# Depthwise convolution moved from TensorE to ScalarE, GpSimd and VectorE for most of the chunks

**Trace summary.** The page is one execution under the profiler, slowest core; times in us unless marked ns, Lnnn a source line. Parts: engine busy times, 40 slices in busy tenths (PEclk is TensorE's granted clock), DMA queues, the critical chain, the costliest instruction groups (busy, mean ns, idle before and its releaser), DMA issues. The chain is left out here.

```text
span 2396.4 us, 46031 instructions; the slowest of 8 cores (2378.1 to 2396.4 us)
## 1 busy us (share of the span) xinstructions
PE 2129.4 (89%) x16194; PEld 1213.7 (51%) x16194; DVE 1271.6 (53%) x2270; ACT 908.9 (38%) x1066; POOL 850.5 (35%) x1185
## 2 busy tenths in 40 slices
PE   4998797988888989997748699999999999999998
PEld 1444354544443445444325456666666666666643
DVE  2327375574473627154447674655647374655653
ACT  1445466766633557788415311111111111111100
POOL 3321202110121211253725364554637364554610
PEclk9999999998999999998769899999999999999999
DMA  8413435456224313138465301001010101100001
GB/s 166 91 32 98 106 104 112 136 98 150 79 89 32 78 17 83 8 111 139 133 79 160 119 1 49 27 27 49 27 49 1 49 27 41 36 27 27 27 27 45
DMA packets 94820, 165.31 MB, mean 69 GB/s; under 512 B 17544, under 2 KB 42248, under 8 KB 94600
## 3 DMA queue, kind: packets, MB, share of 16 engines
q1 hardware_dynamic: 90520, 153.87, 26.2%
q0 software_dynamic: 2304, 8.39, 2.2%
q10 hardware_dynamic: 1776, 0.09, 0.0%
HBM read 137.14 MB, written 33.58 MB: 71 GB/s over the span
## 5 line engine op out<-in xcount | busy, mean ns | idle before, releaser
L913 ACT ACTIVATE a_pt<-a_lp,a_cb 128x1024 bf16<-128x1024 f32 (+3 forms) x640 | 614.4, 987 | 371.6 <-PE a_lp L741 200.1
L1518 POOL TENSOR_SCALAR f_dg<-c_idb,h_c 128x128 bf16<-128x128 bf16 x768 | 564.2, 749 | 518.7 <-PE f_hp L1428 474.7
L1469 PE MATMUL f_op<-f_w2q,f_hq 128*128 128x512 fp8e4 x2048 | 490.8, 382 | 19.0 <-DVE f_hq L1615 9.8
L1499 ACT ACTIVATE f_h<-f_hp,h_c 128x512 bf16<-128x512 f32 x240 | 165.1, 688 | 825.5 <-PE f_hp L1428 825.5
L1416 PE MATMUL f_hp<-h_x,h_w 128*128 128x257 bf16 x1920 | 449.6, 276 | 27.4 <-PEq L614 19.3
L1418 PE MATMUL f_hp<-h_x,h_w 128*128 128x257 bf16 x1920 | 450.8, 278 | 0.0
L1547 DVE TENSOR_TENSOR f_h<-f_hp,h_c 128x514 bf16<-128x514 f32 x240 | 166.0, 692 | 380.6 <-PE f_hp L1418 380.6
L1469 PEld LDWEIGHTS f_op<-f_w2q,f_hq 128*128 128x128 bf16 x2048 | 198.8, 98 | 272.4 <-issue 45.9
L784 PE MATMUL a_fp<-h_c,h_w 128*128 128x512 bf16 x1024 | 270.1, 388 | 32.8 <-ACT a_k L923 13.1
L759 PEld LDWEIGHTS a_av<-a_v,a_pt 128*128 128x128 bf16 x4352 | 208.1, 99 | 167.2 <-issue 92.2
L759 PE MATMUL a_av<-a_v,a_pt 128*128 128x65 bf16 x4352 | 246.0, 197 | 38.4 <-DVE a_at L1108 28.9
(11 more groups left out here) (123 smaller groups left out, 1907.1 us busy)
## 6 DMA issues: line engine op xcount, KB each, us to landing
a_ws<-w SPq DMA_DIRECT2D x192, 256.0 KB
a_xf<-x SPq DMA_DIRECT2D x64, 512.0 KB, 4.1
f_wst<-w SPq DMA_DIRECT2D x32, 512.0 KB, 4.7
out<-f_ob SPq DMA_DIRECT2D x32, 512.0 KB, 3.0
h_x<-xq_s SPq DMA_DIRECT2D x8, 1028.0 KB, 7.7
x_s<-a_x SPq DMA_DIRECT2D x32, 256.0 KB, 2.3
xq_s<-a_xt SPq DMA_DIRECT2D x16, 512.0 KB, 10.5
f_x<-x_s SPq DMA_DIRECT2D x32, 256.0 KB, 3.7
```

Source lines behind the costliest of these rows:

```text
L913: act.activation(ptil[:, (st % 4) * 1024:(st % 4 + 1) * 1024].rearrange("p (h q) -> p h q", h=2)[:, :, o:512], Lps[:, (st % 2) * 1024:(st ...
L1469: h = pe.matmul(ops[:, bank * 512:(bank + 1) * 512], hq[:, hc * 512 + v * 128:hc * 512 + (v + 1) * 128], w2q[:, hc * 1024 + oh * 512:hc * ...
L1499: act.activation(Hb2[:, (C % HB2N) * 512:(C % HB2N + 1) * 512], place(C)[0][:, place(C)[1]:place(C)[1] + 512], AF.Silu, bias=cb_t[:, C % 3 ...
L1518: h = gp.tensor_scalar(dgb[:, (C % 3) * 384 + j * 128:(C % 3) * 384 + (j + 1) * 128], ident_bf[:, :], cw_t[:, j * 32 + hc:j * 32 + hc + 1] ...
```

**Old kernel.**

| | value |
|---|---|
| median of three runs | 2398.92 us |
| profiled execution, its own time | 2397.9 us |
| its span, slowest core | 2396.4 us (cores 2378.1 to 2396.4) |
| mean granted TensorE clock | 0.963 to 0.968 |
| PE / DVE / ACT / POOL busy | 89% / 53% / 38% / 35% |
| 1100 to 1300 us: PE, DVE, ACT, POOL busy; clock | 126.99, 97.83, 87.02, 90.72 of 200 us; 0.81 |
| 1800 to 2000 us: the same | 199.11, 124.41, 32.33, 117.36 of 200 us; 1.00 |

**Computes.**

```python
def act_quant(x):
    scale = 127.0 / jnp.clip(jnp.max(jnp.abs(x), axis=-1, keepdims=True), 1e-05)
    return jnp.clip(jnp.round(x * scale), -128, 127) / scale
def bit_linear(x, w):            # weight_quant: ternary w, one scale
    return jnp.einsum('bsd,hd->bsh', act_quant(x), weight_quant(w))
h = bit_linear(x, w1)                                    # 1024 -> 4096
h = depthwise_conv1d(h.transpose(0, 2, 1), conv_w, conv_b)   # 3 taps along the sequence
h = jax.nn.silu(h.transpose(0, 2, 1))
return bit_linear(h, w2)                                 # 4096 -> 1024

x = x + attn(layernorm(x))
x = x + ffn(layernorm(x))
```

**Patch.** From chunk 44 (the 45th) on no matmul does the convolution. ScalarE multiplies the evicted chunk by the first and by the second tap, shifted by one column, into two float32 buffers; GpSimd adds the two; VectorE multiplies the third shift by its tap and adds that sum; ScalarE applies SiLU to the result. The float32 buffers (two sets of three) and two more chunk buffers lie in `wst`. TensorE may start chunk G when chunk G - 2 is evicted, not when it has gone through SiLU; GpSimd builds no more diagonals. The lag of w2 behind w1 grows from 38 to 40 steps, and quantisation, maxima, the scale's steps, residual loads and stores move two steps later. The first 44 chunks are computed as before.

```diff
--- before.py
+++ after.py
@@ -1276,8 +1276,10 @@
 
     NTL = nseq * NCT
     NG = NTL * 32
-    LAG = 38
-    HB2N = 38
+    LAG = 40
+    HB2N = 40
+
+    OFF = 44
 
     w2_unit_step = [2 + (i * 40) // 32 for i in range(32)]
 
@@ -1301,6 +1303,9 @@
     S2b = fsb("f_s2", [128, 512], F32)
     sm = fsb("f_sm", [128, 16], F32)
     g2c = fsb("f_g2", [128, 8], F32)
+
+    taps = wst[:, 0:3072]
+    Hbx = wst[:, 3072:4096].bitcast(BF16)
     hps = es_f.enter_context(nc.psum_tensor("f_hp", [128, 2048], F32))
     ops = es_f.enter_context(nc.psum_tensor("f_op", [128, 2048], F32))
 
@@ -1315,6 +1320,9 @@
     dg_ready = sem("dg_ready")
     conv_ps = sem("conv_ps")
     silu_out = sem("silu_out")
+    tap_out = sem("tap_out")
+    tap_half = sem("tap_half")
+    tap_sum = sem("tap_sum")
     mx_acc = sem("mx_acc")
     mx_ready = sem("mx_ready")
     mx_ps = sem("mx_ps")
@@ -1333,6 +1341,15 @@
         if G < 32 and G % 4 >= 2:
             return ops, (G % 2) * 1024
         return hps, (G % 2) * 1024
+
+    def chunk(G):
+
+        if G < OFF or G % 4 < 2:
+            return Hbq, (G % 2) * 514
+        return Hbx, (G % 2) * 514
+
+    def tap(C, j):
+        return taps[:, (C % 2) * 1536 + j * 512:(C % 2) * 1536 + (j + 1) * 512]
 
     with nc.Block() as block:
         @block.sync
@@ -1386,11 +1403,11 @@
                         load_unit(u + 4)
                 if hc == 5 and T + 1 < NTL:
                     load_tile(T + 1)
-                P = (G - 46) // 16
-                if G >= 46 and (G - 46) % 16 == 0 and P < 2 * NTL:
+                P = (G - 48) // 16
+                if G >= 48 and (G - 48) % 16 == 0 and P < 2 * NTL:
                     load_x2(P)
-                P = (G - 54) // 16
-                if G >= 54 and (G - 54) % 16 == 0 and P < 2 * NTL:
+                P = (G - 56) // 16
+                if G >= 56 and (G - 56) % 16 == 0 and P < 2 * NTL:
                     store_out(P)
             sync.wait_ge(out_stored[0], 32 * NTL)
             sync.wait_ge(out_stored[1], 32 * NTL)
@@ -1403,13 +1420,15 @@
                 xo = (T % 2) * 4112
                 if hc == 0:
                     pe.wait_ge(xt_loaded[T % 2], 16 * (T // 2 + 1))
-                if G >= 34:
+                if G >= OFF + 2:
+                    pe.wait_ge(h_ready, G - 1)
+                elif G >= 34:
                     pe.wait_ge(silu_out, G - 1)
                 elif G >= 4:
                     pe.wait_ge(silu_out, G - 3)
-                if hc == 3 and T >= 1:
+                if hc == 5 and T >= 1:
                     pe.wait_ge(mx_used, T)
-                if hc == 4 and T >= 1:
+                if hc == 6 and T >= 1:
                     pe.wait_ge(s2_ready, T)
                 for fc in range(8):
                     wsl = w1q[:, hc * 1024 + fc * 128:hc * 1024 + (fc + 1) * 128]
@@ -1434,6 +1453,7 @@
             def max_turn(T, par):
                 po = par * 1024 + 512
                 pe.wait_ge(mx_ready, T + 1)
+                pe.wait_ge(h_ready, min(32 * T + 36, NG))
                 for b in range(4):
                     h = pe.transpose(hps[:, po + b * 128:po + (b + 1) * 128],
                                      hsc[:, b * 128:(b + 1) * 128], ident_f32[:, :])
@@ -1442,6 +1462,7 @@
             def spread_s2(T, par):
                 po = par * 1024 + 512
                 pe.wait_ge(s2_diag, T + 1)
+                pe.wait_ge(h_ready, min(32 * T + 37, NG))
                 for b in range(4):
                     h = pe.matmul(hps[:, po + b * 128:po + (b + 1) * 128], ones_sq[:, :],
                                   hsc[:, 512 + b * 128:512 + (b + 1) * 128],
@@ -1476,11 +1497,11 @@
                 T, hc = divmod(G, 32)
                 if G < NG:
                     w1_chunk(G)
-                if 1 <= G <= NG:
+                if 1 <= G <= OFF:
                     conv(G - 1)
-                if hc == 2 and 1 <= T <= NTL:
+                if hc == 4 and 1 <= T <= NTL:
                     max_turn(T - 1, (G - 1) % 2)
-                if hc == 3 and 1 <= T <= NTL:
+                if hc == 5 and 1 <= T <= NTL:
                     spread_s2(T - 1, (G - 1) % 2)
                 if G >= LAG:
                     w2_unit(G - LAG)
@@ -1492,19 +1513,37 @@
                 sl = wst[:, (u % 4) * 1024:(u % 4 + 1) * 1024]
                 act.activation(sl, sl, AF.Identity, scale=sw[:, 1:2], bias=magic_bc[:, 0:1]).then_inc(wu_scaled, 1)
 
+            def products(C):
+                buf, o = chunk(C)
+                act.wait_ge(h_ready, C + 1)
+                if C < OFF + 2:
+                    act.wait_ge(wu_ready, 32)
+                else:
+                    act.wait_ge(silu_out, C - 1)
+                for j in range(2):
+                    act.mul(tap(C, j), buf[:, o + j:o + j + 512],
+                            cw_t[:, j * 32 + C % 32:j * 32 + C % 32 + 1]).then_inc(tap_out, 1)
+
             def silu(C):
-                act.wait_ge(conv_ps, C + 1)
+                if C < OFF:
+                    act.wait_ge(conv_ps, C + 1)
+                else:
+                    act.wait_ge(tap_sum, C - OFF + 1)
                 if C >= HB2N:
                     act.wait_ge(hs_ready, (C - HB2N) // 2 + 1)
                 act.activation(Hb2[:, (C % HB2N) * 512:(C % HB2N + 1) * 512],
-                               place(C)[0][:, place(C)[1]:place(C)[1] + 512],
+                               place(C)[0][:, place(C)[1]:place(C)[1] + 512] if C < OFF else tap(C, 2),
                                AF.Silu, bias=cb_t[:, C % 32:C % 32 + 1]).then_inc(silu_out, 1)
 
             act.wait_ge(fc_loaded, 48)
             act.wait_ge(magic_set, 1)
-            for G in range(NG + 1):
-                if G >= 1:
+            for G in range(NG + 2):
+                if OFF <= G - 1 < NG:
+                    products(G - 1)
+                if 1 <= G <= OFF:
                     silu(G - 1)
+                elif G >= OFF + 2:
+                    silu(G - 2)
                 for u in w2_units_of(G):
                     scale_unit(u)
 
@@ -1520,12 +1559,18 @@
                                          ALU.mult, ALU.mult)
                 h.then_inc(dg_ready, 1)
 
+            def tap_sums(C):
+                gp.wait_ge(tap_out, 2 * (C - OFF) + 2)
+                gp.tensor_tensor(tap(C, 0), tap(C, 0), tap(C, 1), ALU.add).then_inc(tap_half, 1)
+
             gp.wait_ge(cw_scaled, 1)
             dg_build(0)
             dg_build(1)
             for G in range(NG):
-                if G + 2 < NG:
+                if G + 2 < OFF:
                     dg_build(G + 2)
+                if G >= OFF:
+                    tap_sums(G)
 
         @block.vector
         def _(ve):
@@ -1542,13 +1587,24 @@
                 ve.wait_ge(w1_ps, G + 1)
                 if hc == 0:
                     ve.wait_ge(g1_loaded[T % 2], 16 * (T // 2 + 1))
-                if G >= 2:
+                if 2 <= G < OFF + 2:
                     ve.wait_ge(conv_ps, G - 1)
+                elif OFF <= G < OFF + 4:
+                    ve.wait_ge(wu_ready, 32)
+                elif G >= OFF + 4:
+                    ve.wait_ge(tap_sum, G - 3 - OFF)
+                buf, o = chunk(G)
                 ve.tensor_mul(
-                    Hbq[:, (G % 2) * 514:(G % 2) * 514 + 514].rearrange("p (b c) -> p b c", b=2),
+                    buf[:, o:o + 514].rearrange("p (b c) -> p b c", b=2),
                     bass.AP(place(G)[0][:, :].tensor, place(G)[1], [[2048, 128], [512, 2], [1, 257]]),
                     G1t[:, (T % 2) * 514:(T % 2 + 1) * 514].rearrange(
                         "p (b c) -> p b c", b=2)).then_inc(h_ready, 1)
+
+            def last_tap(C):
+                buf, o = chunk(C)
+                ve.wait_ge(tap_half, C - OFF + 1)
+                ve.scalar_tensor_tensor(tap(C, 2), buf[:, o + 2:o + 514], cw_t[:, 64 + C % 32:65 + C % 32],
+                                        tap(C, 0), ALU.mult, ALU.add).then_inc(tap_sum, 1)
 
             def pair(C):
                 return Hb2[:, (C % HB2N) * 512:(C % HB2N) * 512 + 1024]
@@ -1637,24 +1693,26 @@
             ve.tensor_scalar(cw_t[:, :], cw_t[:, :], mw[:, 0:1], None, ALU.mult).then_inc(cw_scaled, 1)
             for G in range(NG + LAG + 1):
                 T, hc = divmod(G, 32)
-                P = (G - 54) // 16
-                if G >= 54 and (G - 54) % 16 == 0 and P < 2 * NTL:
+                P = (G - 56) // 16
+                if G >= 56 and (G - 56) % 16 == 0 and P < 2 * NTL:
                     finals(P)
                 if G < NG:
                     h_evict(G)
+                if OFF <= G - 1 < NG:
+                    last_tap(G - 1)
                 for u in w2_units_of(G):
                     round_unit(u)
-                q = 16 * (T - 1) + hc - 5
-                quant = T >= 1 and 5 <= hc < 21 and T <= NTL
+                q = 16 * (T - 1) + hc - 7
+                quant = T >= 1 and 7 <= hc < 23 and T <= NTL
                 if quant:
                     quant_scale(q)
```

(10 more changed lines are left out.)

**Outcome.** The kernel now needs 1.1% more time.

The kernel after takes 2427.24 us, median of four runs (2422.4 to 2430.22), beside 2401.05 us for the kernel before in its four. The ratio is 1.0111 (95% interval 1.0075 to 1.0147): 26 us slower, where 96 us faster was forecast. Some executions of every kernel run slower with a lower granted clock on one die; ratios here are formed without them.

The account below looks back on a forecast made before the run. TensorE was taken to set the pace, with VectorE the limit in quantising chunks. 138 us saved, less 34 given back and 8 for late GpSimd sums, is 96; 2399 - 96 = 2303 us, range 2268 to 2345.

Parts of the forecast that it names:

- TensorE's share: From chunk 45 to 256, three 512-column matmuls a chunk leave TensorE: 0.65 us a chunk, 138 us, all on the path.
- VectorE's own work: Where VectorE also quantises, two chunks with the added pass take it 7.7 us against TensorE's 7.06.
- The limit: In quantising chunks VectorE, not TensorE, sets the pace, by 0.3 us a chunk.
- the sum on GpSimd "fits": In each chunk GpSimd's one sum, 1.04 us, replaces three diagonal builds and fits into the 3.53 us chunk.
- What was set aside for contention: 8 us for late GpSimd sums, held up during VectorE's maxima and rounding and then delaying the third tap.
- how far long and short steps even out: VectorE's two-chunk total gives 0.3 us a chunk over 16 chunks of 6.6 tiles: 34 us given back.
- The rival that was named: In quantising chunks TensorE idles and its clock falls near 0.81: over 100 us, ending near 2430; slower had chance 0.06.

**Why the prediction was wrong.**

The forecast was 2303 us (range 2268 to 2345), 96 us faster; the change made the kernel 26 us slower, 2427.24 against 2401.05 us.

**The main cause.** In the half of each tile's steps in which VectorE also quantises the tile before, GpSimd's sum of two float32 operands of 512 columns holds VectorE back by 0.8 to 1.1 us a chunk. While it runs, a maximum takes 1.75 us instead of 0.68, a rounding 1.50 instead of 0.69, a 4-column instruction 1.22 instead of 0.20. Two quantising chunks carry 1.07 + 0.81 = 1.88 us of it, on the engine that the change had just made the limit; from 1330 us on VectorE's running maxima and roundings were busy for 101 us more than before (131.3 instead of 73.8 us, and 131.4 instead of 88.1). With the sum cut from 512 to 16 columns and all else kept, the ratio to the kernel before fell from 1.0111 to 0.9794, which is 76 us. The third tap never had to wait for the sum for more than 1.2 us in all, so it is the hold and not the sum's latency. The Trainium skill, page SBUF - State Buffer, section "SBUF: two separate sides", has a rule that fits: VectorE and GpSimd share a pair of ports under an exclusive lock, for VectorE's instructions in a two-port mode and for those with two SBUF inputs beside a GpSimd instruction that reads SBUF, and the instruction that comes second is blocked until the first ends. The traces here agree: the delay is about 1 us whether VectorE's instruction has 1024 columns or 4, and the held maximum and rounding are both free to run 1.15 us after the sum's start.

**TensorE's share was right.** Taking three 512-column matmuls a chunk off was to save 0.65 us, and in 12 of the 16 steps of a tile that don't quantise a chunk did fall from 4.18 to about 3.52 us. In the other four, around output sums and the scale's steps, it shows little or not (4.7 to 5.1 us against 4.2 to 5.1).

**VectorE's own work was right.** The forecast had 7.7 us for two quantising chunks; with the short sum VectorE worked 7.58 us of them. The limit was foreseen too: VectorE ahead of TensorE in those chunks.

**The step that failed: the sum on GpSimd "fits".** It was costed only by its own length, 1.04 us, beside a step of 3.53 us, and GpSimd did have room: it was busy for 206 of 700 us. What was set aside for contention, 8 us in all, assumed that GpSimd would be the one held up and VectorE's third tap would wait for it; those waits came to 1.2 us, and the hold on VectorE, which the sum put at nothing, to the 76 us above. In the kernel before GpSimd was the one held up: its three 128-column builds took 2.63 us in a step without maximum and 3.58 in one with it, while VectorE's maxima kept to 0.68 us and the minima beside them took 0.78. The new sum turns this round. One piece of GpSimd's work is now 512 columns of two float32 operands instead of 128 columns of one bf16 operand; which of these differences matters was not separated.

**A second, smaller step: how far long and short steps even out.** The forecast took VectorE's mean over two chunks and gave 34 us back for it. But in those chunks w2 waits for a rounding of only one step before (each w2 step takes the next rounded pair of chunks for half of the positions, so the lag of 40 steps doesn't help), and the next eviction waits behind that w2 product, so each long step is paid and each short one wasted: with the short sum two chunks took 8.32 us, of which VectorE waited 0.74. With the sum short and w2 two more steps behind, they took 7.49 us and the ratio went from 0.9794 to 0.9555, 57 us. Together that is 133 us, against the 122 between a forecast of 96 us faster and a result of 26 us slower. So the two causes account for the gap; the 11 us over are about what the ratios' intervals leave open. The 4.5% of that last kernel is a bound and no result: it leaves out most of the second product, and a real kernel has to make that sum somewhere.

**The two don't act singly.** The later w2 alone, on the changed kernel with its whole sum, gave 1.0091, inside the interval of 1.0111: with the hold there, VectorE has no slack that lag could spread.

**The rival that was named.** TensorE idling until its granted clock falls to about 0.81, which was to cost over 100 us, was named as the way to a slower end. The mean granted clock of the slowest core from 1500 to 2200 us was 0.98, and with the short sum 0.99, at a ratio 3% apart. It had a small part, though. On five of the eight cores TensorE's clock dipped once (on the slowest to 0.84 from 2080 to 2120 us), and their last 205 evictions took 899.1 to 900.8 us. On the other three they took 892.5 to 893.5, and 872.9 on every core of the kernel before. So about 8 us of the loss go with that dip and about 20 are there without it; with the short sum a core without the dip took 828.4 us for the same stretch. The forecast's end near 2430 us for this rival lies close to the measured time, but for another reason than it gave.

**What VectorE would have paid instead.** With the second tap as one more pass on VectorE and nothing on GpSimd, the ratio was 1.0117: the same time. Leaving the sum to GpSimd gained nothing over that.

**What to carry to other kernels.**

Work moved to GpSimd has to be costed on VectorE too: here a GpSimd sum of 1.29 us by its record cost a busy VectorE up to 1.08 us, and one more pass on VectorE was as cheap. When work leaves the busiest engine, write down the next engine's load for the busiest stretch, step by step, and ask how many steps of lag lie between it and its consumer; averages held here only once that lag let long and short steps even out. A wait named in the waits view is a place, not a cause: here a later w2 alone took away TensorE's wait for the rounding (72.8 us), other waits grew in its place, and the time stayed.

**What the hardware showed beyond that.**

- The hold isn't confined to VectorE's fast instructions. When the maximum and minimum were put ahead of the third tap, quantisation's product with its two SBUF operands, 1.21 us for 1024 columns, went to 2.29. That is the same +1.08 as the minimum took (0.68 to 1.76) when the third tap was cut to 16 columns.
- The time that GpSimd's record shows for the sum, 1.29 us, is longer than what VectorE loses by it (at most 1.08 us). Why the two differ wasn't tested.
- Whether a sum of bf16 operands, or a GpSimd instruction of 512 columns with a single operand, holds VectorE as long was not run.
